# A transformer block on one core: V's weight columns behind a TensorE register, and the output rows stored by GpSimd's indirect transfers

## The diff under test

V's projection: a one-column tile v_at holds the number 2C; TensorE loads it into a register before each V projection, and the 24 matmuls take their weight columns at that register. The store: SyncE no longer stores. GpSimd makes a tile of row numbers once, and at the end of each pass waits for VectorE's last addition, issues four indirect transfers of 128 rows (one for each token block, each row to the output row that the tile names), waits for all of them, adds 512 to the row numbers, and waits for that. The residual's refill of x2 still waits for the store.

```diff
+        v_at = sb("v_at", [P, 1], mybir.dt.int32)
+        rows_at = sb("rows_at", [P, TT], mybir.dt.uint32)
...
-            def store(f):
-                sp.wait_ge(s_ya, 2 * f + 4)
-                sp.nop(nofuse=True)
-                sp.dma_start(out_t[f], x2[:, :, :]).then_inc(s_out, 16)
-
             def keep_residual(b, first):
...
-                    sp.wait_ge(s_out, 16 * b)
+                    sp.wait_ge(s_out, 16 * TT * b)
...
                 combine_rows(b)
-                if not first:
-                    store(f)
                 keep_residual(b, first)
...
-            store(NB - 1)
-            sp.wait_ge(s_out, 16 * NB)
+            sp.wait_ge(s_out, 16 * TT * NB)
...
+            def store(f):
+
+                pool.wait_ge(s_ya, 2 * f + 4)
+                pool.nop(nofuse=True)
+                for t in range(TT):
+                    pool.indirect_dma_start(out.rearrange("b n c -> (b n) c"),
+                                            bass.IndirectOffsetOnAxis(ap=rows_at[:, t:t + 1], axis=0),
+                                            x2[:, t, :], None).then_inc(s_out, 16)
+                pool.wait_ge(s_out, 16 * TT * (f + 1))
+                pool.nop(nofuse=True)
+                pool.tensor_scalar(rows_at[:, :], rows_at[:, :], N, None, ALU.add).then_inc(s_ri, 1)
+                pool.wait_ge(s_ri, f + 2)
+                pool.nop(nofuse=True)
...
                 combine(b, 0)
                 in_low(b, 0)
-
+                if not first:
+                    store(f)
+
+            pool.iota(rows_at[:, :], [[P, TT]], channel_multiplier=1).then_inc(s_ri, 1)
+            pool.wait_ge(s_ri, 1)
+            pool.nop(nofuse=True)
             pool.wait_ge(s_pre, 1)
...
+            store(NB - 1)
...
                 pe.wait_ge(s_rope, ROPE_STEPS * n + 12)
+                pe.nop(nofuse=True)
+                at = pe.value_load(v_at[0:1, 0:1], min_val=0, max_val=2 * C)
+                v_hi = [wqkv_hi[:, c, bass.ds(at, C)] for c in range(CT)]
+                v_lo = [wqkv_lo[:, c, bass.ds(at, C)] for c in range(CT)]
...
-                        pe.matmul(o, h1_hi[:, c, tok], wqkv_hi[:, c, 2 * C:], start=(c == 0), stop=False)
-                        pe.matmul(o, h1_lo[:, c, tok], wqkv_hi[:, c, 2 * C:], start=False, stop=False)
-                        mm = pe.matmul(o, upper(h1_hi[:, c, tok]), wqkv_lo[:, c, 2 * C:],
+                        pe.matmul(o, h1_hi[:, c, tok], v_hi[c], start=(c == 0), stop=False)
+                        pe.matmul(o, h1_lo[:, c, tok], v_hi[c], start=False, stop=False)
+                        mm = pe.matmul(o, upper(h1_hi[:, c, tok]), v_lo[c],
                                        start=False, stop=(c == CT - 1))
...
             step(dve.memset(mhalf[:, :], -0.5))
+            step(dve.memset(v_at[:, :], 2 * C))
```

More of the change, by code:

```diff
@@ L271, in build @@
         s_x2 = sem("s_x2")
+        s_ri = sem("s_ri")
         def later(b):
@@ L1383, in _ @@
             add_y(NB - 1)
-SILU_STEPS = 6
+SILU_STEPS = 7
 PRE_STEPS = SILU_STEPS + 3 + 6 + 10 + 1
```

## The computation

```python
mod = (silu(c) @ wmod).reshape(16, 6, 1, 256)          # sa, ca, ga, sb, cb, gb
h = layernorm(x) * (1 + ca) + sa
q, k, v = heads(h @ qkv_w.T + qkv_b)                   # q and k are rotated
x = x + ga * (softmax(q @ k.T * scale) @ v @ proj_w.T + proj_b)
h = layernorm(x) * (1 + cb) + sb
x = x + gb * (sum_e combine[:, e] * (silu(h @ w_gate[e]) * (h @ w_up[e])) @ w_down[e] + shared(h))
```

## Where the time went without the edit

| | before |
|---|---|
| time, median of 3 | 2657.32 us (2656.85 to 2658.81) |
| the profiled execution | 2649.37 us, span 2647.5 us, mean granted clock 0.961 |
| TensorE matmul busy | 2373.3 us, 90% |
| VectorE busy | 1568.4 us, 59% |
| ScalarE busy | 1441.8 us, 54% |
| GpSimd busy | 966.7 us, 37% |
| DMA | 189.22 MB, mean 71 GB/s |
| store of the output | 16 transfers of 512 KB, 4.7 us each from issue to landing |

### One profiled run, no edit

The page is one execution under the profiler, slowest core; times in us unless marked ns, Lnnn a source line. Parts: engine busy times, 40 slices in busy tenths (PEclk is TensorE's granted clock), DMA queues, the critical chain, the costliest instruction groups (busy, mean ns, idle before and its releaser), DMA issues.

```text
span 2647.5 us, 39130 instructions
## 1 busy us (share of the span) xinstructions
PE 2373.3 (90%) x10992; PEld 1122.0 (42%) x10992; DVE 1568.4 (59%) x2970; ACT 1441.8 (54%) x2326; POOL 966.7 (37%) x776
## 2 busy tenths in 40 slices
PE   4576989989898998989999898998989899898998
PEld 3123344444444444344444434444443444444444
DVE  4445566574756657465665656666575665747442
ACT  0554636556563655646465564646656365565632
POOL 1333243433434343243433324343332434334245
PEclk8598999999999999999999999999999999999999
DMA  4433151331615133151522415142151513315111
GB/s 107 96 80 89 37 103 49 77 81 44 112 36 96 57 68 90 35 120 31 93 65 58 101 34 112 40 87 73 44 112 37 108 44 76 81 41 107 39 50 48
DMA packets 104981, 189.22 MB, mean 71 GB/s; under 512 B 14064, under 2 KB 63472, under 8 KB 101744
## 3 DMA queue, kind: packets, MB, share of 16 engines
q1 hardware_dynamic: 104816, 187.73, 31.6%
HBM read 144.69 MB, written 34.08 MB: 68 GB/s over the span
## 4 chain that ended last, share of the span: by engine, by line
PE 38%; issue 23%; DVE 13%; POOL 10%; DMA 10%; ACT 4%; SPq 2%; POOLq 0%; DVEq 0%; ACTq 0%
PE S L821 7%; PE S L807 7%; DVE pt L1050 6%; POOL ff L488 4%; DMA part_rows<-pt 4%; DMA ks<-part_rows 3%; PE S L783 3%; POOL pt L504 2%; PE G L728 2%; PE G L726 2%; POOL in_lo L495 2%; PE G L727 2%; DVE ff L1013 2%; PE Y L726 2%; PE Y L728 2%
## 5 line engine op out<-in xcount | busy, mean ns | idle before, releaser
L495 POOL TENSOR_TENSOR in_lo<-ff,in_hi 128x512 fp32r<-128x512 f32 x288 | 376.3, 1307 | 879.8 <-ACT in_hi L576 879.8
L598 ACT ACTIVATE pt<-S 128x512 f32<-128x512 f32 x1024 | 546.6, 600 | 163.9 <-PE S L807 149.1
L1013 DVE SCALAR_TENSOR_TENSOR ff<-ff,G 128x512 f32<-128x512 f32 x288 | 196.9, 684 | 529.9 <-ACT ff L570 511.7
L488 POOL TENSOR_TENSOR ff<-ff,cb 128x512 f32<-128x512 f32 x256 | 328.5, 1283 | 440.1 <-DVE ff L1013 440.1
L587 ACT ACTIVATE pt<-S 128x1024 bf16<-128x1024 f32 x384 | 391.6, 1021 | 175.6 <-PE S L783 118.4
L783 PE MATMUL S<-ks,qs 96*128 96x512 bf16 x1024 | 312.3, 405 | 105.3 <-DMA ks<-part_rows 74.9
L726 PE MATMUL G<-h_hi,wgu_hi 128*128 128x512 f32 x576 | 338.9, 588 | 31.8 <-DVE h_lo L1133 31.8
L726 PE MATMUL U<-h_hi,wgu_hi 128*128 128x512 f32 x576 | 349.4, 607 | 4.7 <-DVE ff L1019 4.7
L726 PE MATMUL Y<-in_hi,wd_hi 128*128 128x512 f32 x576 | 335.6, 583 | 3.1 <-POOL in_lo L495 3.1
L807 PE MATMUL S<-qs,ks 98*128 98x512 bf16 x1024 | 311.2, 384 | 15.3 <-ACT pt L598 14.0
L1050 DVE TENSOR_TENSOR pt<-pt 128x2048 bf16<-128x2048 bf16 (+3 forms) x384 | 314.9, 820 | 9.9
(11 more groups left out here) (141 smaller groups left out, 3129.1 us busy)
## 6 DMA issues: line engine op xcount, KB each, us to landing
cb<-combine_rows SPq DMA_DIRECT2D x256, 256.0 KB, 3.2
part_rows<-pt SPq DMA_DIRECT2D x64, 384.0 KB, 5.8
qs<-part_rows SPq DMA_DIRECT2D x96, 256.0 KB, 9.9
ks<-part_rows SPq DMA_DIRECT2D x96, 256.0 KB, 8.8
xa<-x SPq DMA_DIRECT2D x32, 512.0 KB, 4.5
x<-xa SPq DMA_DIRECT2D x16, 512.0 KB, 2.9
out<-x SPq DMA_DIRECT2D x16, 512.0 KB, 4.7
x<-wffn SPq DMA_DIRECT2D x9, 384.0 KB, 3.6
```

The lines of the kernel that those rows point to most:

```text
L488: pool.tensor_tensor(ff[:, e % 2, :], ff[:, e % 2, :], cb[:, x % 3, :], ALU.mult).then_inc(s_fp, 1)
L495: pool.tensor_tensor(in_lo[:, e % 2, :], ff[:, e % 2, :], in_hi[:, e % 2, :].bitcast(F32), ALU.subtract).then_inc(s_fp, 1)
L598: act.activation(pt[:, g % 2, j, :], S[s % 3], ACT.Exp, scale=SM_SCALE).then_inc(s_ex, 1)
L1013: dve.scalar_tensor_tensor(ff[:, e % 2, :], ff[:, e % 2, :], 1.0, G[:, :], ALU.add, ALU.mult).then_inc(s_fd, 1)
```

## Forecast, written ahead of the run

TensorE was taken to bound the kernel (90% busy). To about 2660 us came 60 us for late GpSimd passes, about 4 us for the final store and 3 us in the prologue: 2724 us predicted, range 2680 to 2800.

## Measured

New time over old: 1.0239, so slower.

The changed kernel takes 2720.26 us (median of 4 runs, 2714.91 to 2727.17) against 2657.09 us: a ratio of 1.0239, 95% interval 1.0214 to 1.0265, some 63 us more. The profiled execution took 2714.91 us, span 2713.0 us against 2647.5.

What follows compares the result with a forecast made beforehand.

Steps and rivals of the forecast that it cites:

- The chain: At a loop pass's end: VectorE's multiply by U ends 7.5 us later, ScalarE has 1.8 us of slack, then score tiles and TensorE stand still.
- Four issues: Indirect store issues in GpSimd's order at the end of a loop pass: estimated 1.2 us each, like one GpSimd pass.
- Landing behind the last issue: GpSimd's wait for the store at the pass's end: 2.5 us, for a quarter of data that took 4.7 us.
- The addition on the row numbers: Small GpSimd addition on the index tile after the store has landed: 1 us.
- GpSimd's return in the loop: GpSimd's loop return after the addition: 3.5 us, hidden in the free time before, taken from ScalarE's 3.82 us of issue.
- The free time: GpSimd's gap between in_lo's end and the next pass's first multiply: 4.3 us, against 11.8 us of added work and return.
- The sum: Loss over the loop: about 5.5 us in each of 14 passes, 77 us; 60 taken, as GpSimd's return may be shorter.
- the prologue's term: TensorE's register load and register-addressed V matmuls: 3 us counted in the prologue.
- The last store: The final store, exposed at the kernel's end: adds about 4 us.
- V's register: TensorE's register load and register-addressed V matmuls: 2 to 3 us per batch by guess, met by idle time; only 3 us counted.

## Afterwards

### Why the prediction was right, and which of its terms were not

The main cause: the store put four issues and a wait for landing into GpSimd's own order at the end of a pass, and GpSimd's next multiply, which VectorE, then ScalarE, then TensorE wait for, started late: 5.5 us in the pass whose timeline is shown, 5.0 us on average at the 13 boundaries between two loop passes (9.8 us from the end of in_lo, GpSimd's last work of a pass, to the multiply, against 4.8 us before). The passes lost 3.6 us each on average, about 56 of the profiled span's 65.5 us (the last multiply of this kind, at the start of the last batch's feed-forward part, starts 56.3 us later than before), and the exposed last store the other 9.

The chain was read rightly from the profile of before. The store was forecast to need more than the 4.3 us that GpSimd had free, and the lateness to pass, less 1.8 us of slack in front of ScalarE's in_hi, to the score tiles and TensorE. The trace after shows each link: VectorE waiting 6.38 us for GpSimd, ScalarE 4.13 us for VectorE, TensorE 3.80 us for ScalarE's copy. Lateness less slack is 3.7 us in that pass (5.5 - 1.8) and 3.2 us on average inside the loop (5.0 - 1.8), where 3.6 us were measured. The 0.4 us over goes along with a lower granted clock: 0.85 on average in the 23.5 us from in_lo's start, 0.92 before; that the clock makes it was not tried apart.

Both ways of bringing GpSimd back nearly in time took most of the loss away. With the same four indirect transfers, but the wait and the addition moved into slot 3 of the next pass, the kernel took 2668.7 us. With the wait kept and one plain transfer instead of four indirect ones, it took 2670.0 us. In the other direction, adding to the kernel before nothing but a wait of GpSimd for SyncE's plain store made it 2732.3 us. So neither indirect addressing nor the wait costs in itself: what counts is GpSimd's whole time away, on average inside the loop 9.8 us with the change, 5.2 us with the wait moved and 5.5 us with the single plain transfer, against 4.8 us free and 1.8 us of slack. The last two lose at most 0.3 us per pass there against the kernel with nothing but V's register (2654.0 us). What they still lose lies mainly elsewhere: 6.0 and 6.8 us at the boundary behind the last loop pass, where GpSimd had no idle time before, and 6.8 and 2.0 us behind the last such multiply.

The Trainium skill says in "DMA: Bandwidth & Descriptors", section "Anatomy of one DMA — SWDGE (gpsimd) path", that a transfer's fixed cost is mostly the completion and not the setup. In this trace an indirect issue held GpSimd for 0.96 us, and 3.9 us passed between the last issue's end and the addition, the movement of the data included. So the larger part lies behind the issue, in agreement with the page; what share of it is completion is not separated here.

The terms, one by one:

- Four issues, forecast at 1.2 us each: right, by luck. They took 0.96 us (the first 1.09) with 0.30 us between them, 4.88 us for four; the forecast had borrowed the time of a GpSimd pass over a tile, 1.26 us.
- Landing behind the last issue, forecast at 2.5 us from the share of the data: too small. GpSimd waited 3.4 to 4.3 us at the boundaries inside the loop, but for the first (2.1 us). The amount of data alone does not set it: behind the last batch, with no other transfer of the kernel beside it, the same wait was 1.59 us.
- The addition on the row numbers, forecast at 1 us, for which no row of the kernel before stood: too large, 0.23 us.
- GpSimd's return in the loop, forecast at 3.5 us: wrong. It was taken from ScalarE's 3.82 us of "issue" (time in which it waited for nothing that the profile shows) at the same boundary; GpSimd needed 0.64 us from the addition to the multiply. This is the step that failed. Its 2.9 us too many and the addition's 0.8, less the 1.4 us that the landing was short by, made the lateness 7.5 us instead of 5.5 us and the loss 5.5 us per pass instead of 3.6.
- The free time, read as 4.3 us at one boundary and taken for all: 4.8 us on average inside the loop (4.25 to 5.45 us), and none behind the last loop pass, where the loss was 5.9 us. The loss was counted for 14 boundaries; the store stands at 15.
- The sum was saved by caution: 77 us were worked out, 60 us were taken because GpSimd's return might be shorter, and about 56 us were measured there. The doubt was about the right term, but how much was taken off was not worked out; that the total came so near (67 us forecast, 63 us measured) is in part luck, as the last store came out larger and the prologue's term smaller than forecast.
- The last store, forecast at 4 us: too small, 9.6 us. From the end of VectorE's last addition to the end of the span it was 3.5 us before and 13.1 us after: 0.8 us to the first issue, 4.85 us of issues, 1.6 us of landing, 0.2 us of addition, and 5.6 us more in which no engine shows an instruction. With the single plain transfer these last were 1.7 us. What fills them stays open.
- V's register, forecast at 2 to 3 us per batch that fall into idle time, and 3 us in the prologue: the price was a guess for which no row stood, and no run shows it. To count nothing per batch was right, for another reason, and the 3 us did not show either. With the register alone the kernel took 2654.0 us against 2655.6 us (ratio 0.9995, 0.9986 to 1.0005). The stretch of V matmuls is 3.01 us, 3.00 us before: no idle time had to absorb anything.

TensorE's sequencer takes the load of V's column number early, while matmuls ahead of the V projection have still to start. At the last V projection the load was taken at 2432.0 us and took some 0.3 us, the arithmetic and the check of the value behind it ended by 2432.7, and the first V matmul began at 2433.12:

```profile
L865 PEldq TENSOR_LOAD <-v_at x16: 299/303/483, 49.4 to 2432.0; - x16
L865 PEldq FUSED_REGOPS  x16: 151/151/165, 50.0 to 2432.4; - x16
L865 PEldq SEQ_ASSERT  x16: 18/18/24, 50.2 to 2432.6; - x16
```

```profile
2432.41 0.59 PE L741 MATMUL U<-h_hi,wgu_hi 128*128 128x512 f32 x1
2432.84 0.40 PE L742 MATMUL U<-h_lo,wgu_hi 128*128 128x512 f32 x1
2433.08 0.40 PE L743 MATMUL U<-h_hi,wgu_lo 128*128 128x512 bf16 x1
2433.12 0.48 PE L872 MATMUL S<-wqkv_hi,h_hi 128*128 x1
```

The first three of these lines give an instruction's shortest, middle and longest duration in ns and the first and last start; the others are TensorE's timeline. So the load and its arithmetic ran under the up products of the slot, with some 0.4 us in hand. The Trainium skill gives TensorE a queue of 64 instructions ("TensorE: Matmul & The Clock Gate", the table at the top); the lead in this trace agrees with a sequencer that runs ahead, and the depth itself is not shown here.

### What to carry to other kernels

Before a transfer moves to an engine that also computes, add up what that engine's order gets: issues, landing, what follows the landing, and compare the sum with the idle time in front of its next operation plus the slack of whoever reads that; here nearly only the excess cost, and it cost in every pass. Read the idle time at each kind of boundary: here it was 4.8 us on average inside the loop and none behind the last loop pass. Where the sum is too large, move the wait to a later place in the engine's order or issue fewer transfers: here either one took away about 50 of 63 us. TensorE's register load cost nothing that shows here, where the sequencer reached it before the last earlier matmuls had started.

### What the runs showed of the hardware that was not expected

An engine's "issue" gap at a loop's end is not the same for all engines: ScalarE shows 3.33 us at the boundary of the changed kernel, while GpSimd is back 0.64 us after its addition in the very same place. In the kernel before, ScalarE shows this gap at all 13 boundaries between two loop passes (3.41 to 5.05 us), and none behind the last loop pass, where GpSimd had no idle time either: the free time of one engine stood behind another engine's gap. An indirect transfer of 128 rows of 1 KB held GpSimd for 0.96 us, and one plain transfer of all 512 rows for 0.85 us, so the bytes of a transfer did not set its price on GpSimd here. And the granted clock in the 23.5 us from in_lo's start fell with the length of GpSimd's time away: 0.92 on average before (4.8 us), 0.85 with the change (9.8 us) and 0.76 where GpSimd waited for SyncE's store (10.9 us). The passes of the last two lost some 0.4 and 1.3 us more than lateness less slack; that the clock makes this difference was not shown.
